# A fused recurrence, mixture of experts and low-rank layer: reordered first group

**Profile.** One profiled execution on the slowest core, in us unless ns is written; L12 is line 12 of the kernel. 1 busy time (PEld: TensorE's weight loads), 2 busy tenths in 40 slices (PEclk: granted clock), 3 DMA queues, 4 the chain that ended last, 5 costly groups with the idle time before them and its releaser, 6 DMA issues.

```text
span 219.3 us, 2999 instructions
## 1 busy us (share of the span) xinstructions
PE 211.3 (96%) x878; PEld 141.8 (65%) x878; DVE 183.5 (84%) x383; ACT 174.4 (80%) x298; POOL 54.2 (25%) x48
## 2 busy tenths in 40 slices
PE   8989999999989899999999999999999999999993
PEld 8646364476756667676766767676767856675662
DVE  3797989998899968988889878989789798992684
ACT  2898797938879689996899788996799848954872
POOL 1002063222540226222260225321270225100100
PEclk9999999999999999999999999999999999999999
DMA  6990092006300265002900146002920147004701
GB/s 190 354 312 4 20 318 86 1 10 248 140 0 0 84 185 205 3 0 95 357 22 3 55 145 275 0 3 90 288 94 3 51 135 289 0 3 140 304 27 69
DMA packets 10128, 25.27 MB, mean 115 GB/s; under 512 B 1408, under 2 KB 3456, under 8 KB 9984
## 3 DMA queue, kind: packets, MB, share of 16 engines
q1 hardware_dynamic: 9680, 24.81, 32.8%
q10 hardware_dynamic: 432, 0.27, 0.5%
HBM read 22.45 MB, written 2.62 MB: 114 GB/s over the span
## 4 chain that ended last, share of the span: by engine, by line
ACT 34%; PE 20%; DVE 15%; DMA 15%; issue 10%; POOL 3%; SPq 3%; DVEq 0%; POOLq 0%; ACTq 0%
ACT L286 11%; DMA gates<-gate_dram 8%; ACT gated_hi L380 7%; DMA gate_dram<-gate_T 5%; ACT bank L367 5%; DVE h_gated L705 3%; PE bank L1097 3%; PE bank L1048 3%; PE bank L935 3%; POOL x_decay L498 3%; PE bank L937 3%; PE bank L936 3%; ACT silu L356 2%; DMA small<-in_small 2%; ACT gate_sum L319 2%
## 5 line engine op out<-in xcount | busy, mean ns | idle before, releaser
L935 PE MATMUL bank<-x_hi,w_hi 128*128 128x512 f32 x105 | 54.5, 519 | 0.3 <-DVE w_lo L807 0.3
L286 ACT ACT_TABLE_LOAD x38 | 48.8, 1283 | 1.4 <-PEq L1227 0.7
L705 DVE TENSOR_TENSOR h_gated<-bank,gates 128x512 f32<-128x512 f32 x56 | 37.3, 682 | 6.4 <-DMA gates<-gate_dram 4.0
L936 PE MATMUL bank<-x_hi,w_lo 128*128 128x512 f32 x105 | 41.1, 392 | 0.0
L937 PE MATMUL bank<-x_lo,w_hi 128*128 128x512 f32 x105 | 41.1, 391 | 0.0
L367 ACT ACTIVATE bank<-bank 128x512 f32<-128x512 f32 x56 | 32.4, 582 | 10.0 <-PE bank L937 9.3
L1048 PE MATMUL bank<-h_shared,w_down 128*128 128x512 f32 x64 | 30.2, 596 | 0.3 <-DVE h_shared L695 0.2
L1097 PE MATMUL bank<-h_gated,w_down 128*128 128x512 f32 x58 | 29.5, 596 | 0.4 <-DVE h_gated L705 0.4
L935 PEld LDWEIGHTS bank<-x_hi,w_hi 128*128 128x128 f32 x105 | 19.7, 188 | 13.8 <-issue 8.7
L936 PEld LDWEIGHTS bank<-x_hi,w_lo 128*128 128x128 f32 x105 | 19.8, 188 | 10.2 <-issue 7.4
L695 DVE SCALAR_TENSOR_TENSOR h_shared<-silu,bank 128x512 f32<-128x512 f32 x32 | 21.6, 678 | 3.7 <-ACT silu L356 3.4
(11 more groups left out here) (159 smaller groups left out, 375.3 us busy)
## 6 DMA issues: line engine op xcount, KB each, us to landing
gates<-gate_dram SPq DMA_DIRECT2D x32, 512.0 KB, 5.4
out_T<-out_sb SPq DMA_DIRECT2D x7, 256.0 KB, 2.0
x_all<-in_xT SPq DMA_DIRECT2D x1, 1280.0 KB, 9.5
u_in<-in_uD SPq DMA_DIRECT2D x8, 128.0 KB, 3.1
x_all<-in_xT SPq DMA_DIRECT2D x3, 256.0 KB, 4.2
w_raw<-in_r1T SPq DMA_DIRECT2D x1, 512.0 KB, 5.7
w_down<-in_r2T SPq DMA_DIRECT2D x1, 512.0 KB, 7.6
gate_dram<-gate_T SPq DMA_DIRECT2D x8, 64.0 KB
```

What stands on the lines that cost most here:

```text
L286: nc.scalar.preload_act_table_set(name)
L705: tt(h_gated[k % NH][:], UP[e][:], gates[g % 2][:, e * N:(e + 1) * N], ALU.mult).then_inc(h_gated_ready, 1)
L935: nc.tensor.matmul(out, w_hi[:, w, :], hi, start=True, stop=False)
L936: nc.tensor.matmul(out, w_lo[:, w, :], hi, start=False, stop=False)
```

**Starting point.**

- time, median of 3 runs: 221.77 us
- time of the profiled execution: 221.11 us
- its span: 219.3 us
- PE (matmul) busy: 211.3 us, 96%
- VectorE (DVE) busy: 183.5 us, 84%
- ScalarE (ACT) busy: 174.4 us, 80%
- GpSimd (POOL) busy: 54.2 us, 25%
- granted TensorE clock: full in all 40 slices

**Task.**

```python
f, i = sigmoid(x @ W_f.T + b_f), sigmoid(x @ W_i.T + b_i)      # gates of the recurrence
rate = f / (f + i + EPS) + EPS
new  = i / (f + i + EPS) * (x @ W_h.T + b_h)                    # the candidate, gated
x = x + cumsum(suffix_product(rate) * new) + cumprod(rate) * cond            # x1

s = sigmoid(concat(x, cond) @ W_router.T)                       # 8 experts
_, top = top_k(s + router_bias, 2)
gates = s[top] / (sum(s[top]) + 1e-9)                           # 1/2 each where the sum is 0
shared = sum_e (silu(x @ s_w1[e].T) * (x @ s_w3[e].T)) @ s_w2[e].T / 2
routed = sum_e gates[e] * (gelu(x @ r_w1[e].T) @ r_w2[e].T)
x = x + (shared + routed) / 4                                   # x2

x = x + gelu(x @ W.T + fc_bias + low_rank(x) + cond)            # x3
x = x + mask * x
```

**Modification.** In the first group the choice of experts is made without the candidate of group 2 in its midst; the candidate follows behind the shared products. The two uses of `chosen` each compare `above` with 2 themselves, in all groups. The low part of x1 is made on GpSimd once the gates are transposed, and the low part of the routed weights comes before the last shared product. The copy into `carry` is made ahead of the normalization instead of ahead of the scan. The low part of the later shared weights is made in group 1 behind its comparison. The wait for the second bank of a pair stands between the two products.

```diff
@@ -34,8 +34,8 @@
 INDEX = ROUTE_BIAS + E
 SMALL = INDEX + 2
 
-GATE_STEPS = 13
-KEPT_STEP = 6
+GATE_STEPS = 12
+KEPT_STEP = 5
 SETUP_STEPS = 8
 BIAS_STEP = 2
 
@@ -110,7 +110,7 @@
 
         score_rows = sb("score_rows", [128, S])
         score = sb("score", [128, S])
-        t8 = {n: sb(n, [128, GB, E]) for n in ("biased", "above", "chosen", "kept", "even", "gate_a")}
+        t8 = {n: sb(n, [128, GB, E]) for n in ("biased", "above", "kept", "even", "gate_a")}
         t1 = {n: sb(n, [128, GB]) for n in ("denom", "empty2", "divisor", "inv_denom")}
         pairs = {n: sb(n, [128, GB, E, E]) for n in ("lead", "beaten")}
         gate_cols = sb("gate_cols", [128, S])
@@ -520,6 +520,8 @@
 
             pool.wait_ge(x1_ready, 1)
             gate_total(1)
+            pool.wait_ge(gates_T_ready, 1)
+            split_x1(0)
             for g in range(GROUPS - 1):
                 new_infos(g + 1)
                 scale(g + 1)
@@ -547,8 +549,12 @@
                 nc.vector.tensor_tensor_scan(backwards(suffix), backwards(rate), backwards(pad_one), 1.0, ALU.mult, ALU.add)\
                     .then_inc(suffix_ready, 1)
 
+            def carry_in(g):
+                if g >= 2:
+                    dve.wait_ge(decay_ready, g - 1)
+                nc.vector.tensor_copy(seq(carry)[:, :, 0:1], cond[:, GB * g:GB * (g + 1)].unsqueeze(2)).then_inc(carry_ready, 1)
+
             def decay_product(g):
-                nc.vector.tensor_copy(seq(carry)[:, :, 0:1], cond[:, GB * g:GB * (g + 1)].unsqueeze(2)).then_inc(carry_ready, 1)
                 dve.wait_ge(carry_ready, g)
                 dve.wait_ge(x_decay_ready, g - 1)
                 nc.vector.tensor_tensor_scan(decay[:], rate[:], carry[:], 0.0, ALU.mult, ALU.add).then_inc(decay_ready, 1)
@@ -664,19 +670,18 @@
             def count(g):
                 link = gate_link(g, 3)
                 link(nc.vector.tensor_reduce(t8["above"][:], pairs["beaten"][:], AX.X, ALU.add))
-                link(nc.vector.tensor_scalar(t8["chosen"][:], t8["above"][:], 2.0, None, ALU.is_lt))
-                link(tt(t8["kept"][:], t8["chosen"][:], sc, ALU.mult))
+                link(nc.vector.scalar_tensor_tensor(t8["kept"][:], t8["above"][:], 2.0, sc, ALU.is_lt, ALU.mult))
 
             def divisors(g):
-                link = gate_link(g, 6)
+                link = gate_link(g, 5)
                 link(nc.vector.tensor_reduce(t1["denom"][:], t8["kept"][:], AX.X, ALU.add))
                 link(nc.vector.tensor_scalar(t1["empty2"][:], t1["denom"][:], 1e-9, 2.0, ALU.is_le, ALU.mult))
                 link(nc.vector.scalar_tensor_tensor(t1["divisor"][:], t1["denom"][:], 1e-9, t1["empty2"][:], ALU.add, ALU.add),
                      wait=False)
-                link(tt(t8["even"][:], t8["chosen"][:], wide(t1["empty2"]), ALU.mult))
+                link(nc.vector.scalar_tensor_tensor(t8["even"][:], t8["above"][:], 2.0, wide(t1["empty2"]), ALU.is_lt, ALU.mult))
 
             def chosen_gates(g):
-                link = gate_link(g, 10)
+                link = gate_link(g, 9)
                 if g == 0:
                     dve.wait_ge(padding_ready, 1)
                 link(nc.vector.reciprocal(t1["inv_denom"][:], t1["divisor"][:]), wait=False)
@@ -796,10 +801,6 @@
             first_residual1(1)
             candidates(1)
 
-            def first_x1_low():
-                dve.wait_ge(x1_hi_ready, 1)
-                tt(x1_lo[0][:], x1[0][:], x1_hi[0][:].bitcast(F32), ALU.subtract).then_inc(x1_lo_ready, 1)
-
             def shared_low(first, past):
                 dve.wait_ge(shared_split, 1)
                 pairs = [t[:, W1:WR, :].rearrange("p (h s) c -> p h s c", h=2)[:, :, first:past, :]
@@ -826,17 +827,17 @@
             def first_step():
                 turn_scores(0)
                 compare(0)
-                candidates(2)
+                count(0)
                 shared(0, 0)
-                count(0)
                 divisors(0)
                 chosen_gates(0)
                 gates_out(0)
                 shared(0, 1)
                 shared(0, 2)
-                first_x1_low()
+                routed_low()
                 shared(0, 3)
-                routed_low()
+                candidates(2)
+                carry_in(1)
                 normalize(1)
                 suffix_product(1)
                 expert(0, 0)
@@ -851,7 +852,6 @@
                 expert(0, 6)
                 expert(0, 7)
                 shared_low(0, 1)
-                shared_low(1, SU)
 
             def start(g):
                 nxt = g + 1 < GROUPS
@@ -859,6 +859,8 @@
                     x_low(g + 2)
                 turn_scores(g)
                 compare(g)
+                if g == 1:
+                    shared_low(1, SU)
                 effective(g)
                 count(g)
                 residual2(g - 1)
@@ -870,6 +872,7 @@
                 if g + 2 == APART:
                     x_low(APART)
                 if nxt:
+                    carry_in(g + 1)
                     normalize(g + 1)
                 shared(g, 2)
                 if nxt:
@@ -1002,8 +1005,9 @@
                     pe.wait_ge(inp_ready, 1)
                 if h == 0 and s == 1:
                     pe.wait_ge(forget_ready, 2)
+                whole_product(PAIRS[s][0][:, side(h)], W1 + s, side(h))
+                if h == 0 and s == 1:
                     pe.wait_ge(inp_ready, 2)
-                whole_product(PAIRS[s][0][:, side(h)], W1 + s, side(h))
                 last = whole_product(PAIRS[s][1][:, side(h)], W3 + s, side(h))
                 if h == 1:
                     last.then_inc(shared_mm, 1)
```

**Predicted.** TensorE was taken to bound the kernel once the first group is past, so first-group gains arrive whole. They sum to 0.2 + 0.85 + 0.35 = 1.4 us, taking 221.77 to 220.4 us, range 219.4 to 221.6.

**Effect.** Change in run time: -1.1%.

The changed kernel took 219.25 us (median of 6 runs, 218.71 to 219.78), the kernel before 221.57 us (median of 6, 221.04 to 222.33). The ratio is 0.9891 with a 95% interval of 0.9863 to 0.9919: about 2.4 us faster, where 1.4 us had been forecast. Part of that is the base: the forecast started from 221.77 us, the median of three runs, where the median of six is 221.57 us.

The account below looks back on a forecast made before the run.

Parts of the forecast that it names:

- TensorE bounds the kernel once the first group is past: Steady stretch after the first group: 25.00 us has 25.00 us of PE busy at the full granted clock.
- The first group's sum: Forecast gain, all from the first group: 0.2 + 0.85 + 0.35 = 1.4 us.
- the bank's wait: First group, second pair of banks: first product no longer needs the second sigmoid (0.23 us idle); about 0.2 us sooner.
- third term: Carry's copy and x1's low part leave VectorE's products, large weight subtraction goes behind group 1's comparison; 0.35 us in the sum.
- wait for w_lo: TensorE's 0.34 us wait at 40.32 should go, since VectorE can run ahead; TensorE's work from 31 to 38 allows no more.
- The choice chain of the first group: Candidate of group 2 leaves, a 0.22 us step is merged: transposed gates, and gated products after their transfer, 0.85 to 0.9 us sooner.
- The copy's 0.77 us: First group: the carry's copy (0.77) no longer stands between VectorE's products, which lets VectorE run ahead of TensorE.
- x1's low part on GpSimd: Added work: x1's low part takes a GpSimd slot, with slack by the forecast's count; no size of its own.
- The weight subtraction in group 1's choice: Said to have slack; strongest way to slower: it delays group 1's gates by its length, with GpSimd and VectorE hold-ups, 222.9 us.
- What the first group wins should arrive whole at the end: The change acts ahead of the TensorE-bound stretch, so the first group's gain, 1.4 us in sum, reaches the end whole.

**Why the prediction was wrong.**

The forecast was 1.4 us faster, all of it from the first group; measured were 2.4 us (ratio 0.9891, 0.9863 to 0.9919). The direction was right, the size too small. In what follows a group's x2 residual is the VectorE instruction that makes its x2, and places in a trace are counted from the start of group 0's x1 (its first half). The traces are of one run each, so their differences show where time was won and the medians how much. In the traces the changed kernel had won 1.75 us by group 0's x2 residual, where 1.4 had been forecast, and 2.26 us by the end.

**The step that failed: "TensorE bounds the kernel once the first group is past".** It was read from a window of 25.00 us in which TensorE was busy for 25.00 us, and nothing was forecast for later groups. But in that stretch the kernel needed 25.00 us for a group before and 24.85 after, and the changed kernel's window also reads 25.00 of 25.00. Each of the two groups looked at in the kernel before held two short waits, 0.3 us of ScalarE for x1 and 0.3 us of TensorE's weight load for the x2 residual. Two of VectorE's small steps stood ahead of these: the copy into carry (0.19 us pitch) behind the candidate on the way to x1, and the separate comparison with 2 (0.22 us pitch) ahead of x2. The change takes both off. With only these two edits, and the first group in its old order, the kernel took 219.83 us where the kernel before took 221.83 in the same set (ratio 0.9927, 0.9902 to 0.9953), and was 1.3 us shorter in the trace: 0.65 us up to group 0's x2 residual, which follows two choices and one copy, and 0.73 us more by that of group 6, less about 0.1 us in the last group. One of the two was nearly enough for the steady stretch: a group took 24.88 us with the step merged and the copy left (and the first group in its new order), 24.89 us with the copy alone moved. With both, the two waits are gone and a group takes 24.83 to 24.85 us; that this is TensorE's own work is argued from the waits that are left, and no run shows it. Nor is the gain kept whole: the changed kernel won 0.96 us between the x2 residuals of groups 0 and 4 and lost 0.41 us again by that of group 6, since the two rounds between took 24.59 and 23.61 us before and 24.83 and 23.78 after.

**Main cause of the outcome.** Two nearly equal parts: the merged step and the early copy, which act in every group, 1.3 us in the trace, half of it by group 0's x2 residual; and the first group's new order, 1.1 us (with it alone the ratio is 0.9949, 0.9929 to 0.9969, and the rounds from group 1 to 4 take 25.00 us as before). Both together shorten the trace by 2.26 us.

**The first group's sum came near partly by luck.** Taken back one at a time, the candidate's move, the bank's wait, the early copy and x1's low part cost 0.63, 0.44, 0.19 and 0.12 us at group 0's x2 residual, and the comparison left out of two choices is 0.44 us by its pitch, an estimate: some 1.8 us, where 1.75 were won. The forecast's third term, 0.35 us for TensorE's wait for w_lo, is not among them.

**The choice chain of the first group: right in size, its path left open.** Expected were 0.85 to 0.9 us for the candidate's leaving and the merged step. The gates were transposed 1.33 us sooner, of which 0.45 belong to the bank's wait, so 0.88 to the chain. With the candidate put back, the gates came 0.65 us later and group 0's x2 residual 0.63 us later. The forecast took the gates' transfer for what ends VectorE's wait ahead of the first gated product. With the candidate put back it was, for 0.32 us, and with the merged step and the early copy alone too, for 0.16 us; in the changed kernel VectorE has no idle time there. But TensorE's shared and routed products, and the normalization that waits for ScalarE, were 0.65 us late in the run with the candidate put back before any gate was used. Which of the two paths makes the 0.63 us was not tested.

**The bank's wait: right in mechanism, mis-sized.** Forecast were 0.2 us, from the idle time shown in front of the matmuls. Putting the wait back moved the router's product by 0.45 us and the x2 residual of group 0 by 0.44 us.

**The wait for w_lo: wrong.** Its 0.34 us "should go", since VectorE would run ahead. In the changed kernel TensorE waits 0.34 us for it again. The subtraction of 256 columns takes 1.23 us, 37.76 to 38.99, where that of 768 columns, with no GpSimd instruction beside it, takes 0.96 us. GpSimd's subtraction for x1 ran from 37.43 to 38.70. Both come behind the same x1, that of group 1: GpSimd's subtraction started 2.07 us and VectorE's 2.40 us behind it, where they had started 2.09 and 2.40 us behind it before. So both came sooner by the same amount and met again. With x1's low part back on VectorE, TensorE began the routed products 0.45 us later, the wait for w_lo was gone, and the matmul behind it came only 0.13 us later (24.21 against 24.08 us behind x1). So the wait is time by which TensorE is ahead of VectorE here, and not a cost of its own.

**The copy's 0.77 us: off in the first group.** It was counted as time that VectorE would be rid of. The copy was long because GpSimd's product was running. With the copy gone, the scan behind it met the same product and took 2.20 us instead of 1.23. With the copy put back into the changed kernel, copy and scan together took 2.17 us up to the next product, and without the copy the scan alone took 2.12 us up to it.

The Trainium skill (SBUF — State Buffer, section Who interferes with whom) says that a VectorE instruction with two SBUF inputs contends with a GpSimd instruction that reads SBUF, and that one with at most one SBUF input, outside the modes that use both ports, does not. The trace agrees for the scan, with two inputs in SBUF: it ended 1.09 us behind GpSimd's product. It agrees for the products that take one input from PSUM, which kept their 0.66 to 0.69 us beside GpSimd's. The copy has one SBUF input and was held all the same, ending 0.02 us behind GpSimd's product. For the modes that use both ports the same section of the Trainium skill says that whoever issues first has the ports for the whole instruction and the other "fully blocks"; that the copy ran in such a mode no run shows.

**x1's low part on GpSimd: no size was given, and it is small.** Back on VectorE it cost 0.12 us at group 0's x2 residual, and no measurable time.

**The weight subtraction in group 1's choice: not tested by itself.** It was named as what could delay that group's gates. They were transposed 1.69 us sooner than before (30.68 against 32.37 us behind x1), about as much as all else there, and the subtraction took 0.96 us, with no GpSimd instruction beside it.

**"What the first group wins should arrive whole at the end": in part.** With the first group's order alone it did: 1.12 us at group 0's x2 residual, 1.1 us at the end. In the changed kernel, putting the candidate back cost 0.63 us at that residual and still 0.63 us at that of group 5, but 0.31 us at that of group 6 and 0.29 us at the end of the profiled run; the bank's wait cost 0.44, 0.44, 0.28 and 0.26 us. The medians of these kernels lie 0.76 and 0.95 us above the changed kernel's, in another set of runs. So what takes it up lies in one round, from group 5 to group 6: 23.78 us in the changed kernel, 23.46 and 23.62 with these edits taken back. In the first case 0.20 us of it stand ahead of the transposition of group 6's gates, which starts 0.43 us behind the step before it in the changed kernel and 0.23 us with the candidate put back; with the bank's wait it is 0.45 us, so that is not the whole reason, and what it is stays open.

**What to carry to other kernels.**

Measure the length of a steady round from one landmark to the next, over several rounds and on the engine that is taken for the bound, and search it for short waits in front of weight loads and other engines, before you call it bound by an engine whose busy share is full; a step of 0.2 us on the way around it counts again in every round, until something else sets the round (here two such steps gave 0.15 us a round together). An instruction that is long only because another engine holds what it needs is not a cost that goes away when it is moved: look at what will stand in its place at that time. If two edits shorten the same round down to the same floor, test each alone and both, since taking back one of them shows almost nothing. When everything behind an edit moves by the same amount, the run shows that the edit counts and not by which path: compare what the other engines wait for ahead of the place that you think is the cause.

**What the runs showed of the hardware.**

The hold between VectorE and GpSimd reached further than expected: a copy of 4 columns (0.98 us instead of 0.15), a scan (2.20 instead of 1.23), and the other way round a GpSimd product behind VectorE's suffix scan (2.19 instead of 1.19 to 1.30 us). A stop of TensorE cost 0.45 us where the idle time shown was 0.22 us. The start of the same first instruction of x1 differed by up to 1.49 us between the traces (14.28 to 15.77), although no edit stands ahead of it, which is as much as most of the effects looked for. One execution took 539.86 us, with TensorE busy for 534.1 us instead of 210.6, where three others of the same kernel took 219.14 to 219.87 us.
